# Second attention of a two-layer block on eight cores: key groups and query groups reordered over the engines

## The chip, the cores and the metric

The kernel runs as one program on the 8 cores of one Trainium2 chip (two dies of four cores). The metric is the device time of the slowest core, in microseconds (us). Each core computes the first layer for one batch element (256 tokens, so two cores do the same one) and the second layer for 128 of these tokens.

## The reference, cut to what matters

Two layers, each an attention and a feed-forward part on top of a residual. The change is in the attention of the second layer:

```python
q = (x @ wq).reshape(B, L, 16, 128);  k = (x @ wk).reshape(B, L, 4, 128)
v = (x @ wv).reshape(B, L, 4, 128)
q = rms_norm(q, q_norm_w);  k = rms_norm(k, k_norm_w)
k_ctx = rms_norm((h_ctx_kv @ wk_ctx).reshape(B, T, 4, 128), k_norm_w)
q = q * cos + rotate_half(q) * sin          # k likewise, k_ctx not
k_full = concat([k_ctx, k]);  v_full = concat([v_ctx, v])   # 256 context + 256 own keys
scores = einsum(q, k_full) / sqrt(128) + causal mask
out = softmax(scores) @ v_full;  return out @ wo
```

x is layer-normalised before it. There are 16 query heads and 4 key heads; a query group u is the four heads that share key head u.

## The kernel before, in words

The program is four blocks, one after the other, each with its own instruction streams per engine and a barrier of all engines at its end: first attention (L271), first feed-forward (L705), second attention (L954), second feed-forward (L1409). A barrier begins with a drain on each engine: it waits until that engine's work has ended. `keep_warm` (L82) issues matmuls of 512 columns on a constant tile whose result nobody reads.

Weights arrive as float32 and are split on POOL into two bf16 halves in place (`split_in_place`, L826), and each product is three bf16 matmuls. POOL does these splits for WVC, WKC, WK, WV, WQ, WO and WA in the first attention, in that order, each when its load has landed; the late weights follow in the second attention, behind the splits of keys and queries. The rope tables (`ropeK`, `ropeQ`) are loaded on SP's queue behind WQ and ahead of WO.

The second attention opens with these steps, and the order on each engine is written by hand:

- PE (from L1188): 7 `keep_warm` matmuls, the transposes of the normalised x (L1191), the key projection in two chunks cc of two key heads each (L1198; banks 2 and 3), the projection of query group 0 (L1205; group u in bank 4+u), the mean squares of both key chunks (L1221, matmuls of one column), query groups 1 and 2, the replication of the key scales over all partitions (L1227, one float32 matmul of 512 columns per chunk), the sums of squares of query groups 0 and 1 (L1213, one column), query group 3, the sums of groups 2 and 3, then the scores (L1248) and the mask (L1249). The scores of group 0 wait for both key chunks; their second head waits for the roots of the sums of all 16 heads. Then come the values (L1325), two heads of group 1, 7 `keep_warm` matmuls, and the loop over the groups with transposes of the weights (L1260) and the products with V (L1273).
- DVE (from L1061): the layer norm, the multiplication of the five rope tables by the norm weights (L1065), the low half of x (L1067). `turn_halves` (L952) multiplies the two swapped halves of the partitions by the sine table. Key chunk 0, then chunk 1, are turned out of PSUM into `ropeT` (L1071, L952) and the two parts added (L1076); `diagonals` (L878) forms the reciprocals (L882) and puts them on diagonals for both chunks (L884); then query group 0 is turned (L1083, L952), both key chunks are scaled (L1093), group 0 is added up (L1088), and group 1 is turned and added up. Then it takes the maxima of the scores.
- ACT (from L985): squares of the key chunks and of query groups, the root for the keys (L999), and for query groups 2 and 3 three copies out of PSUM into `QX` (L1003 to L1005), plain and with the halves swapped; then the root for the queries.
- POOL (from L960): the splits of the key chunks, of query groups 0 and 1, then `turn_queries` (L969) for groups 2 and 3: two multiplications by the tables (L972), an addition (L974), a split; then the late weights.

Of the kernel before, what the change touches and what calls it, by code (L numbers as in the profile page):

```python
# [12 lines left out]
P = 128  # L13
# [112 lines left out]
def setup(p):  # L126

    p.X = p.sb("X", [P, TB, D])
    p.XO = p.sb("XO", [P, D])
    p.identf = p.sb("identf", [P, P])  # L130
    p.identb = p.sb("identb", [P, P], BF16)
    p.eps = p.sb("eps", [P, 3])
    p.idle = p.sb("idle", [P, 1])
    p.warm = p.sb("warm", [P, 512], BF16)
    p.ones = p.sb("ones", [P, P])
    p.ones1 = p.ones[0:1, :]
    p.mean128 = p.sb("mean128", [P, P])
# [28 lines left out]
    p.split_done, p.out_stored = p.sems(p.top, "split_done out_stored")  # L166
# [62 lines left out]
def first_attention(p):  # L229
# [13 lines left out]
    with ExitStack() as c:  # L243
# [27 lines left out]
        with nc.Block() as block:  # L271
# [21 lines left out]
            def _(g):  # L293
# [44 lines left out]
                split_weights(p, g, "WVC WKC WK WV WQ WO WA")  # L338
# [342 lines left out]
def first_ffn(p):  # L681
# [3 lines left out]
    with ExitStack() as c:  # L685
# [19 lines left out]
        with nc.Block() as block:  # L705
# [72 lines left out]
            def _(pe):  # L778
# [100 lines left out]
def diagonals(p, v, rooted, inverted, done, n):  # L879

    v.wait_ge(rooted, n)
    v.reciprocal(p.krms[:, 1, :], p.krms[:, 0, :]).then_inc(inverted, 1)  # L882
    v.wait_ge(inverted, n)
    v.tensor_tensor(p.diag[:, :, :], p.identf[:, :].rearrange("p (o n) -> p o n", o=1).broadcast_to([P, 2 * KV1, P]),  # L884
                    p.krms[:, 1, :].rearrange("p (c o) -> p c o", o=1).broadcast_to([P, 2 * KV1, P]), ALU.mult).then_inc(done, 1)
# [24 lines left out]
def second_attention(p):  # L910
# [3 lines left out]
    with ExitStack() as c:  # L914
# [9 lines left out]
        QX = sb("QX", [P, 2, 2, CH])  # L924
# [4 lines left out]
        ON = sb("ON", [P, REP1, HD1])  # L929
# [24 lines left out]
        with nc.Block() as block:  # L954
# [5 lines left out]
            def _(g):  # L960
                for cc in range(2):
                    g.wait_ge(s_kt, cc + 1)
                    split_in_place(g, p.KT[:, 2 * cc:2 * cc + 2, T1:T1 + S, :]).then_inc(s_ktlo, 1)
                def queries(u):
                    g.wait_ge(s_qt, u + 1)
                    split_in_place(g, QT[:, REP1 * u:REP1 * u + REP1, :, :]).then_inc(s_qtlo, 1)

                def turn_queries(u):
                    late = Chain(g, s_late, 3 * (u - 2))  # L969
                    g.wait_ge(s_xq, u - 1)  # L970
                    for i, table in enumerate((CQ, SQ2)):
                        late.add(g.tensor_tensor(four(QX[:, u - 2, i, :]), four(QX[:, u - 2, i, :]), over(table, 4), ALU.mult))  # L972
                    late.wait()
                    late.link(g.tensor_tensor(words_f32(QT[:, REP1 * u:REP1 * u + REP1, :, :]), four(QX[:, u - 2, 0, :]), four(QX[:, u - 2, 1, :]), ALU.add))  # L974
                    split_in_place(g, QT[:, REP1 * u:REP1 * u + REP1, :, :]).then_inc(s_qtlo, 1)

                queries(0)
                queries(1)
                g.wait_ge(s_tab, 5)
# [5 lines left out]
            def _(act):  # L985
# [3 lines left out]
                for cc in range(2):  # L989
                    act.wait_ge(s_kp, cc + 1)  # L990
                    act.activation(sq[:, cc, :], bank[2 + cc][:, :], ACT.Square).then_inc(s_ksq, 1)

# [3 lines left out]

                squares(0)
                act.wait_ge(s_kms, 1)
                act.activation(p.krms[:, 0, :], bank[0][:, 0:2 * KV1], ACT.Sqrt, bias=p.eps[:, 2:3]).then_inc(s_krms, 1)  # L999
                for u in range(1, KV1):  # L1000
                    squares(u)
                    if u >= 2:
                        act.activation(QX[:, u - 2, 0, :], Qb(u)[:, :], ACT.Copy)  # L1003
                        act.activation(QX[0:HD1 // 2, u - 2, 1, :], Qb(u)[HD1 // 2:HD1, :], ACT.Copy)
                        act.activation(QX[HD1 // 2:HD1, u - 2, 1, :], Qb(u)[0:HD1 // 2, :], ACT.Copy).then_inc(s_xq, 1)  # L1005
# [51 lines left out]
            def _(v):  # L1057
# [4 lines left out]
                v.wait_ge(p.loaded["rope"], 32)  # L1062
                v.wait_ge(p.loaded["qkw"], 16)
# [4 lines left out]
                v.wait_ge(s_tab, 5)  # L1068
                for cc in range(2):
# [7 lines left out]
                diagonals(p, v, s_krms, s_kinv, s_kdiag, 1)  # L1077
                ch.wait()

                def rotate(u):  # L1080

                    v.wait_ge(s_qsq, u + 1)
                    ch.add(v.tensor_tensor(four(T[:, 0, 1 - u, :]), four(Qb(u)[:, :]), over(CQ, 4), ALU.mult))  # L1083
                    for ins in turn_halves(v, T[:, 1, 1 - u, :], Qb(u), SQ, 4):
                        ch.add(ins)

                def turn_queries(u):
                    v.tensor_tensor(words_f32(QT[:, REP1 * u:REP1 * u + REP1, :, :]), four(T[:, 0, 1 - u, :]), four(T[:, 1, 1 - u, :]), ALU.add).then_inc(s_qt, 1)  # L1088

                rotate(0)  # L1090
                for cc in range(2):
# [3 lines left out]
                turn_queries(0)  # L1095
                v.wait_ge(s_kt, 2)
                rotate(1)
                ch.wait()
                turn_queries(1)
# [86 lines left out]
            def _(pe):  # L1186
# [8 lines left out]
                for cc in range(2):  # L1195
# [4 lines left out]
                    mm.then_inc(s_kp, 1)  # L1200

# [13 lines left out]

                pe.wait_ge(p.split_done, p.HAVE["WQ"])
                queries(0)
                for cc in range(2):
                    pe.wait_ge(s_ksq, cc + 1)
                    for n in range(4):  # L1220
                        mm = pe.matmul(bank[0][:, 4 * cc + n:4 * cc + n + 1], sq[:, cc, n * P:(n + 1) * P], p.mean128[:, 0:1], start=True, stop=True)  # L1221
                mm.then_inc(s_kms, 1)
                queries(1)
                queries(2)
                pe.wait_ge(s_kdiag, 1)
                for cc in range(2):
                    pe.matmul(bank[cc][:, :], p.ones[:, :], p.diag[:, 4 * cc:4 * cc + 4, :], start=True, stop=True).then_inc(s_krep, 1)  # L1227
# [10 lines left out]
                def scores(u, h):  # L1238
# [6 lines left out]
                    if h % 2 == 0:  # L1245
                        pe.wait_ge(s_qtlo, u + 1)
# [16 lines left out]
                def product(u, k):  # L1263
# [4 lines left out]
                    if u == 0 and k == 0:  # L1268
                        pe.wait_ge(p.ctx_sems["vlo"], TB)
                        pe.wait_ge(s_xq, 1)  # L1270
# [38 lines left out]
                def output(u):  # L1309
                    pe.wait_ge(s_olo, u + 1)  # L1310
                    if u == 0:
                        pe.wait_ge(p.split_done, p.HAVE["WO"])
                        pe.wait_ge(s_xq, 2)
# [8 lines left out]
                for t in range(TB):  # L1322
                    pe.wait_ge(s_qt, t + 1)
# [5 lines left out]
                pe.wait_ge(s_xq, 2)  # L1329
# [439 lines left out]
```

## Time and profile before

| what | us |
|---|---|
| median of 3 runs | 211.12 (210.71 to 211.37) |
| the profiled execution, its own time | 212.25 |
| its span on its slowest core, core 1 | 210.5 |
| spans of the eight cores | 205.4 to 210.5 |

The profiled execution lies 1.13 above the median, and its time is 1.75 more than the span of its slowest core. The busy shares on core 1 are PE 88%, DVE 67%, ACT 45%, POOL 43%. A "granted clock" is the share of 2.4 GHz that TensorE was given: 1.00 is 2.4 GHz, 0.50 is 1.2 GHz. Where a timeline row has "xN", N instructions of one kind follow each other; the second column is the time from the start of the first to the end of the last. A float32 matmul is counted as two. In brackets stands the idle time ahead of the row and who ended it. The end of a matmul is modelled and overlaps the next one's start, so durations on PE are best taken from start to start.

### The profile page before, as it was taken

What the parts mean: (1) busy time and instruction counts of PE and PEld (TensorE: products, weight loads), DVE (VectorE), ACT (ScalarE), POOL (GpSimd) and SP (SyncE); (2) the same over time, 40 slices, a digit from 0 to 9 for tenths busy, and PEclk for the clock granted to TensorE, in tenths of its full rate; (3) what the DMA queues carried; (4) which work ended last, traced back from release to release, by engine and by line L of the source; (5) the groups of instructions that cost most, each with busy time, mean ns of one, the idle gap of its engine ahead of it and who ended that gap; (6) DMA issues with size and microseconds to landing.
All of it is one profiled execution on the core that took longest, in us unless ns stands there. A gap on an engine that the chain in (4) does not pass through costs nothing. (4 is left out here: it accounts for less than half of the span.)

```text
span 210.5 us, 3884 instructions; the slowest of 8 cores (205.4 to 210.5 us)
## 1 busy us (share of the span) xinstructions
PE 185.3 (88%) x1518; PEld 132.6 (63%) x1518; DVE 141.5 (67%) x316; ACT 95.7 (45%) x195; POOL 91.2 (43%) x105
## 2 busy tenths in 40 slices
PE   7069889999799979677899988999998999999994
PEld 2038665764547643337885466677875889888872
DVE  6266589685694779754998657758464761856663
ACT  3010359985535541512438656564626374322310
POOL 8995338797000300300058999999980000000000
PEclk9855899999999999859999999999999999999999
DMA  5899999960000000039999000000000000000000
GB/s 149 246 306 330 338 265 328 317 242 15 2 3 0 0 0 0 3 103 288 298 310 315 12 3 0 3 0 0 3 0 2 3 3 0 0 3 2 3 0 25
DMA packets 11608, 20.61 MB, mean 98 GB/s; under 512 B 1732, under 2 KB 7494, under 8 KB 11334
## 3 DMA queue, kind: packets, MB, share of 16 engines
q1 hardware_dynamic: 10374, 19.48, 29.5%
q10 hardware_dynamic: 928, 0.79, 1.3%
q0 software_dynamic: 288, 0.10, 0.4%
q8 instruction: 12, 0.20, 0.4%
q14 instruction: 6, 0.05, 0.1%
HBM read 20.33 MB, written 0.13 MB: 97 GB/s over the span
## 5 line engine op out<-in xcount | busy, mean ns | idle before, releaser
L826 POOL TENSOR_TENSOR kv_room<-kv_room 128x512 bf16<-128x512 f32 x6 | 6.6, 1118 | 52.2 <-POOLq L271 19.4
L463 DVE TENSOR_REDUCE NM<-pair 128x2 bf16<-128x512 f32 (+1 forms) x24 | 15.8, 688 | 5.8 <-PE pair L578 3.8
L1639 PE MATMUL d<-zm,WB 128*128 128x256 bf16 x168 | 19.3, 273 | 0.3 <-DVE zm L1513 0.3
L1639 PEld LDWEIGHTS d<-zm,WB 128*128 128x128 bf16 x168 | 16.3, 98 | 2.3 <-issue 0.5
L1016 ACT ACTIVATE E<-c,bias,rq 128x512 f32<-128x512 f32 x16 | 12.3, 774 | 4.9 <-DVE bias L1108 4.9
L1117 DVE TENSOR_TENSOR ropeT<-c,ropeT 128x512 bf16<-128x512 f32 x16 | 10.7, 685 | 5.6 <-ACT ropeT L1024 5.6
L826 POOL TENSOR_TENSOR WB<-WB 128x448 bf16<-128x448 f32 x16 | 14.3, 937 | 0.0
L1024 ACT ACTIVATE ropeT<-c 128x512 bf16<-128x512 f32 x16 | 9.2, 599 | 9.4 <-PE c L1260 9.4
L1248 PE MATMUL c<-kv_room,QT 128*128 128x512 bf16 x48 | 13.0, 387 | 0.1
L79 ACT ACT_TABLE_LOAD x8 | 10.3, 1283 | 3.6 <-issue 3.4
L1273 PE MATMUL c<-kv_room,ropeT 128*128 128x128 bf16 x144 | 10.1, 218 | 1.3 <-DVE ropeT L1117 1.2
L1273 PEld LDWEIGHTS c<-kv_room,ropeT 128*128 128x128 bf16 x144 | 8.9, 96 | 2.8 <-DVE ropeT L1117 1.8
L85 PE MATMUL pair<-warm 128*128 128x512 bf16 x31 | 9.4, 452 | 1.3 <-POOL warm L294 1.3
L1103 DVE TENSOR_REDUCE nm<-c 128x1 f32<-128x512 f32 x16 | 10.5, 680 | 0.1
L1654 PE MATMUL d<-WQ,WDA 128*128 128x256 bf16 x84 | 10.3, 272 | 0.0
L1260 PE MATMUL c<-identf,E 128*128 128x128 f32 x64 | 9.1, 273 | 0.0
L388 ACT ACTIVATE kv_room<-pair 128x512 f32<-128x512 f32 x15 | 8.0, 620 | 2.5 <-PE pair L602 2.5
L826 POOL TENSOR_TENSOR WQ<-WQ 128x4096 bf16<-128x4096 f32 x1 | 7.0, 7016 | 4.4 <-DMA WQ<-WQ_in 4.4
L1654 PEld LDWEIGHTS d<-WQ,WDA 128*128 128x128 bf16 x84 | 8.2, 97 | 1.0
L476 DVE CAST Qt<-pair 2x512 bf16<-2x512 f32 x8 | 5.6, 697 | 3.9 <-PE pair L592 3.8
L367 ACT ACTIVATE Qt<-pair,cols 99x512 bf16<-99x512 f32 x8 | 5.6, 708 | 5.4 <-PE pair L534 5.4
L580 PE MATMUL pair<-Km,Qt 99*128 99x512 bf16 x16 | 6.1, 380 | 1.7 <-DVE NM L463 1.7
(308 smaller groups left out, 480.5 us busy)
## 6 DMA issues: line engine op xcount, KB each, us to landing
WB<-WB_in SPq DMA_DIRECT2D x1, 3584.0 KB, 16.2
WQ<-WQ_in SPq DMA_DIRECT2D x1, 2048.0 KB, 16.1
WO<-WO_in SPq DMA_DIRECT2D x1, 2048.0 KB, 19.7
WG<-WG_in SPq DMA_DIRECT2D x1, 1792.0 KB, 15.2
WDA<-WDA_in SPq DMA_DIRECT2D x1, 1792.0 KB, 24.5
raw<-w12T_in SPq DMA_DIRECT2D x1, 1408.0 KB, 15.3
WA<-WA_in SPq DMA_DIRECT2D x1, 1024.0 KB, 22.5
WD<-WD_in SPq DMA_DIRECT2D x1, 896.0 KB, 19.6
```

Of the source, the lines that this page charges most:

```text
L79: act.activation(p.idle[:, :], p.eps[:, 0:1], function)
L85: pe.matmul(out, p.warm[:, 0:P], p.warm[:, :], start=True, stop=True)
L463: v.tensor_reduce(out, src, AX.X, ALU.max, negate=True).then_inc(s_fa, 1)
L826: return g.tensor_tensor(half(words, 1), words_f32(words), half(words, 0), ALU.subtract)
L1016: act.activation(E[:, u % 2, h, :], Sb(h)[:, :], ACT.Exp, bias=bias[:, u % 2, h:h + 1], scale=rq[:, 1, REP1 * u + h:REP1 * u + h + 1], acc ...
L1024: act.activation(PTs[:, i % 4, 0, :], turned(u, k)[:, :], ACT.Copy).then_inc(s_phi, 1)
L1103: ch.add(v.tensor_reduce(nm[:, u % 2, h:h + 1], Sb(h)[:, :], AX.X, ALU.max, negate=True))
L1117: v.tensor_tensor(PTs[:, i % 4, 1, :], turned(u, k)[:, :], PTs[:, i % 4, 0, :], ALU.subtract).then_inc(s_plo, 1)
L1248: pe.matmul(Sb(h)[:, :], half(QT[:, REP1 * u + h, :, :], x), half(p.KT[:, u, :, :], y), start=(i == 0), stop=False)
L1273: mm = pe.matmul(bank[6][:, h * P:(h + 1) * P], PTs[:, i % 4, x, h * P:(h + 1) * P], half(p.V[:, k, u * HD1:(u + 1) * HD1, :], y), start=( ...
L1639: mm = pe.matmul(lora(m, w), half(p.WB[:, w, t, m * P:(m + 1) * P, :], x), zm[:, y, w, t, :], start=(i == 0), stop=(i == 3 * ET1 - 1))
L1654: mm = pe.matmul(ranks(t), half(p.WDA[:, m, t * P:(t + 1) * P, :], x), HW[:, y, m, :], start=(m == 0 and i == 0), stop=(m == MT1 - 1 and i ...
```

## The change

1. The five rope tables are multiplied by the norm weights on POOL in the first attention, between the splits of WQ and WO; DVE only waits for them.
2. Six more `keep_warm` matmuls stand at PE's end of the first feed-forward.
3. PE's order becomes: key chunk 0, query group 0, means 0, key chunk 1, query group 1, scales 0, means 1, query group 2, sums 0 and 1, query group 3, scales 1, sums 2 and 3.
4. DVE's order becomes: turn chunk 0, diagonals 0, turn group 0 (into the free half of `E`), scale chunk 0, add up group 0, turn chunk 1, diagonals 1, scale chunk 1. Query group 1 is no longer DVE's.
5. ACT copies group 1 out of PSUM too, and takes the key root per chunk. POOL's order becomes: split chunk 0, split group 0, turn group 1, split chunk 1, turn group 2, turn group 3.
6. `QX` gets a third group, and `ON` moves into the room of the diagonals. The scores wait for the key split of their own chunk.

```diff
-                split_weights(p, g, "WVC WKC WK WV WQ WO WA")
+                split_weights(p, g, "WVC WKC WK WV WQ")
+                g.wait_ge(p.loaded["rope"], 32)
+                g.wait_ge(p.loaded["qkw"], 16)
+                for table, w in ((p.ropeK[:, 0, :], 1), (p.ropeK[:, 1, :], 1), (p.ropeQ[:, 0, :], 0), (p.ropeQ[:, 1, :], 0), (p.ropeQ[:, 2, :], 2)):
+                    g.tensor_scalar(table, table, p.qkw[:, w:w + 1], None, ALU.mult).then_inc(p.tables, 1)
+                split_weights(p, g, "WO WA")
...
+                keep_warm(p, pe, G[0][:, 0:512], 6)
...
-                queries(0)
-                queries(1)
-                g.wait_ge(s_tab, 5)
-                turn_queries(2)
+                keys(0)
+                g.wait_ge(s_qt, 1)
+                split_in_place(g, QT[:, 0:REP1, :, :]).then_inc(s_qtlo, 1)
+                g.wait_ge(p.tables, 5)
+                turn_queries(1)
+                keys(1)
+                turn_queries(2)
                 turn_queries(3)
...
+                key_squares(0)
                 squares(0)
+                key_roots(0)
+                key_squares(1)
+                squares(1)
+                out_of_bank(1)
+                key_roots(1)
+                for u in (2, 3):
                     squares(u)
+                    out_of_bank(u)
...
-                for table, w in ((CK, 1), (SK, 1), (CQ, 0), (SQ, 0), (SQ2, 2)):
-                    v.tensor_scalar(table, table, p.qkw[:, w:w + 1], None, ALU.mult).then_inc(s_tab, 1)
+                v.wait_ge(p.tables, 5)
...
+                rotate_keys(0)
+                diagonals(p, v, s_krms, s_kinv, s_kdiag, 1, slice(0, KV1))
+                ch.wait()
+                v.wait_ge(s_qsq, 1)
+                ch.add(v.tensor_tensor(four(QR[:, 0, :]), four(Qb(0)[:, :]), over(CQ, 4), ALU.mult))
+                for ins in turn_halves(v, QR[:, 1, :], Qb(0), SQ, 4):
+                    ch.add(ins)
+                scale_keys(0)
+                v.tensor_tensor(words_f32(QT[:, 0:REP1, :, :]), four(QR[:, 0, :]), four(QR[:, 1, :]), ALU.add).then_inc(s_qt, 1)
+                rotate_keys(1)
+                diagonals(p, v, s_krms, s_kinv, s_kdiag, 2, slice(KV1, 2 * KV1))
+                scale_keys(1)
...
+                own_keys(0)
                 pe.wait_ge(p.split_done, p.HAVE["WQ"])
                 queries(0)
+                key_means(0)
+                own_keys(1)
                 queries(1)
+                key_scales(0)
+                key_means(1)
                 queries(2)
-                pe.wait_ge(s_krot, 4)
+                pe.wait_ge(s_krot, 2)
                 sums(0)
                 sums(1)
                 queries(3)
+                key_scales(1)
                 sums(2)
                 sums(3)
-                pe.wait_ge(s_ktlo, 2)
...
                     if h % 2 == 0:
+                        pe.wait_ge(s_ktlo, u // 2 + 1)
                         pe.wait_ge(s_qtlo, u + 1)
```

## Rows read from the trace of the kernel before

**Rows 1.** Span and mean granted clock of the slowest core.
```profile
core 1: 210.5 us, clock 0.951
```
**Rows 2.** Timeline of PE on core 1, opening of the second attention.
```profile
95.78 2.78 PE L1198 MATMUL c<-hT,WK 128*128 128x256 bf16 x24 [1.50 <-DVE hT L1067]
98.40 1.54 PE L1205 MATMUL c<-hT,WQ 128*128 128x128 bf16 x24
99.77 1.90 PE L1221 MATMUL c<-mean,room 128*128 128x1 f32 x16
101.53 2.91 PE L1205 MATMUL c<-hT,WQ 128*128 128x128 bf16 x48
105.04 1.98 PE L1227 MATMUL c<-kv_room,ones 128*128 128x512 f32 x4 [0.60 <-DVE kv_room L884]
106.86 1.84 PE L1213 MATMUL c<-ones,room 128*128 128x1 f32 x16
...
109.94 1.90 PE L1213 MATMUL c<-ones,room 128*128 128x1 f32 x16
111.70 0.84 PE L1248 MATMUL c<-kv_room,QT 128*128 128x512 bf16 x3
...
112.79 0.85 PE L1248 MATMUL c<-kv_room,QT 128*128 128x512 bf16 x3
...
119.44 1.67 PE L85 MATMUL c<-warm 128*128 128x512 bf16 x7
```
**Rows 3.** Timeline of DVE on core 1, the same stretch.
```profile
97.99 0.69 DVE L1071 TENSOR_TENSOR ropeT<-c,ropeK 128x512 f32<-128x512 f32 x1 [2.35 <-ACT room L991]
...
100.76 0.68 DVE L1071 TENSOR_TENSOR ropeT<-c,ropeK 128x512 f32<-128x512 f32 x1
...
103.53 0.20 DVE L882 RECIPROCAL krms<-krms 128x8 f32<-128x8 f32 x1
103.76 1.23 DVE L884 TENSOR_TENSOR kv_room<-identf,krms 128x1024 f32<-128x1024 f32 x1
104.91 0.68 DVE L1083 TENSOR_TENSOR ropeT<-c,ropeQ 128x512 f32<-128x512 f32 x1
...
107.06 1.28 DVE L1093 TENSOR_TENSOR kv_room<-ropeT,c 128x512 f32<-128x512 f32 x2
108.26 1.15 DVE L1088 TENSOR_TENSOR QT<-ropeT 128x512 f32<-128x512 f32 x1
...
111.49 0.69 DVE L1088 TENSOR_TENSOR QT<-ropeT 128x512 f32<-128x512 f32 x1
```
**Rows 4.** Timeline of POOL on core 1, first attention and second.
```profile
40.91 7.02 POOL L826 TENSOR_TENSOR WO<-WO 128x4096 bf16<-128x4096 f32 x1 [1.33 <-DMA WO<-WO_in]
...
107.83 2.49 POOL L826 TENSOR_TENSOR kv_room<-kv_room 128x512 bf16<-128x512 f32 x2 [19.37 <-DVE kv_room L1093]
...
113.26 2.53 POOL L972 TENSOR_TENSOR QX<-QX,ropeQ 128x512 f32<-128x512 f32 x2
```
**Rows 5.** Timelines on core 0 around the barrier: PE, then DVE.
```profile
85.54 1.80 PE L811 MATMUL pair<-W,h2T 128*128 128x256 bf16 x12 [0.34 <-ACT h2T L728]
88.64 1.67 PE L85 MATMUL c<-warm 128*128 128x512 bf16 x7 [1.31 <-PEq L705]
...
92.41 2.78 PE L1198 MATMUL c<-hT,WK 128*128 128x256 bf16 x24 [1.50 <-DVE hT L1067]
```
```profile
87.89 0.43 DVE L775 BATCH_NORM_STATS2 ln_stats<-X 128x6 f32<-128x256 f32 x1
```
**Rows 6.** PE on core 1 around the same barrier.
```profile
86.57 2.41 PE L811 MATMUL pair<-W,h2T 128*128 128x256 bf16 x12 [0.34 <-ACT h2T L728]
90.28 3.14 PE L85 MATMUL c<-warm 128*128 128x512 bf16 x7 [1.30 <-PEq L705]
```
**Rows 7.** Core 1 by stretch; the last three columns: granted clock, DMA share, GB/s.
```profile
88.00:92.00 4.00, 2.70 (x10) 0.89 (x8) 2.68 (x10) 1.01 (x3) 0.46 (x1) 0.50 0.00 0
```
**Rows 8.** Core 2 by stretch, the same columns.
```profile
108.00:112.00 4.00, 3.78 (x17) 1.84 (x18) 2.66 (x5) 3.17 (x6) 3.05 (x4) 0.74 1.00 300
```

More of the change, by code:

```diff
@@ L165, in setup @@
     p.loaded = dict(zip(names, p.sems(p.top, " ".join("in_" + n for n in names))))
-    p.split_done, p.out_stored = p.sems(p.top, "split_done out_stored")
+    p.split_done, p.out_stored, p.tables = p.sems(p.top, "split_done out_stored tables")
     p.HAVE = {n: i + 1 for i, n in enumerate(EARLY + [n for n, *_ in LATE_PIECES])}
@@ L876, in context_roots, with diagonals @@
     act.activation(p.krms[:, 0, :], p.pair[1][:, 0:2 * KV1], ACT.Sqrt, bias=p.eps[:, 2:3]).then_inc(p.ctx_sems["rms"], 1)
-def diagonals(p, v, rooted, inverted, done, n):
+def diagonals(p, v, rooted, inverted, done, n, cols=slice(0, 2 * KV1)):
+    count = cols.stop - cols.start
     v.wait_ge(rooted, n)
-    v.reciprocal(p.krms[:, 1, :], p.krms[:, 0, :]).then_inc(inverted, 1)
+    v.reciprocal(p.krms[:, 1, cols], p.krms[:, 0, cols]).then_inc(inverted, 1)
     v.wait_ge(inverted, n)
-    v.tensor_tensor(p.diag[:, :, :], p.identf[:, :].rearrange("p (o n) -> p o n", o=1).broadcast_to([P, 2 * KV1, P]),
-                    p.krms[:, 1, :].rearrange("p (c o) -> p c o", o=1).broadcast_to([P, 2 * KV1, P]), ALU.mult).then_inc(done, 1)
+    v.tensor_tensor(p.diag[:, cols, :], p.identf[:, :].rearrange("p (o n) -> p o n", o=1).broadcast_to([P, count, P]),
+                    p.krms[:, 1, cols].rearrange("p (c o) -> p c o", o=1).broadcast_to([P, count, P]), ALU.mult).then_inc(done, 1)
 def context_scales(p, pe, c, out):
@@ L960, in _, with keys, turn_queries @@
             def _(g):
-                for cc in range(2):
+                def keys(cc):
                     g.wait_ge(s_kt, cc + 1)
                     split_in_place(g, p.KT[:, 2 * cc:2 * cc + 2, T1:T1 + S, :]).then_inc(s_ktlo, 1)
-                def queries(u):
-                    g.wait_ge(s_qt, u + 1)
-                    split_in_place(g, QT[:, REP1 * u:REP1 * u + REP1, :, :]).then_inc(s_qtlo, 1)
[L968 to L975, printed above, removed]
-                queries(0)
-                queries(1)
-                g.wait_ge(s_tab, 5)
+                def turn_queries(u):
+                    late = Chain(g, s_late, 3 * (u - 1))
+                    g.wait_ge(s_xq, u)
+                    for i, table in enumerate((CQ, SQ2)):
+                        late.add(g.tensor_tensor(four(QX[:, u - 1, i, :]), four(QX[:, u - 1, i, :]), over(table, 4), ALU.mult))
+                    late.wait()
+                    late.link(g.tensor_tensor(words_f32(QT[:, REP1 * u:REP1 * u + REP1, :, :]), four(QX[:, u - 1, 0, :]), four(QX[:, u - 1, 1, :]), ALU.add))
+                    split_in_place(g, QT[:, REP1 * u:REP1 * u + REP1, :, :]).then_inc(s_qtlo, 1)
+                keys(0)
[4 more added lines that the diff above has]
+                keys(1)
                 turn_queries(2)
@@ L988, in _, with key_squares, key_roots @@
                 act.activation(hT[:, 0, :, :], bank[0][:, :].rearrange("p (k n) -> p k n", k=KD), ACT.Copy).then_inc(s_hhi, 1)
-                for cc in range(2):
+                def key_squares(cc):
                     act.wait_ge(s_kp, cc + 1)
                     act.activation(sq[:, cc, :], bank[2 + cc][:, :], ACT.Square).then_inc(s_ksq, 1)
+                def key_roots(cc):
+                    act.wait_ge(s_kms, cc + 1)
+                    act.activation(p.krms[:, 0, KV1 * cc:KV1 * cc + KV1], bank[cc][:, 0:KV1], ACT.Sqrt, bias=p.eps[:, 2:3]).then_inc(s_krms, 1)
                 def squares(u):
@@ L995, in squares, with out_of_bank @@
                     act.activation(room[:, (2 + u) % 4, :], Qb(u)[:, :], ACT.Square).then_inc(s_qsq, 1)
-                squares(0)
-                act.wait_ge(s_kms, 1)
-                act.activation(p.krms[:, 0, :], bank[0][:, 0:2 * KV1], ACT.Sqrt, bias=p.eps[:, 2:3]).then_inc(s_krms, 1)
-                for u in range(1, KV1):
+                def out_of_bank(u):
+                    act.activation(QX[:, u - 1, 0, :], Qb(u)[:, :], ACT.Copy)
+                    act.activation(QX[0:HD1 // 2, u - 1, 1, :], Qb(u)[HD1 // 2:HD1, :], ACT.Copy)
+                    act.activation(QX[HD1 // 2:HD1, u - 1, 1, :], Qb(u)[0:HD1 // 2, :], ACT.Copy).then_inc(s_xq, 1)
+                key_squares(0)
+                squares(0)
+                key_roots(0)
[4 more added lines that the diff above has]
+                for u in (2, 3):
                     squares(u)
[L1002 to L1005, printed above, removed]
+                    out_of_bank(u)
                 act.wait_ge(s_qss, KV1)
@@ L1076, in _, with scale_keys @@
                     ch.add(v.tensor_tensor(T[:, cc, 0, :], T[:, cc, 0, :], T[:, cc, 1, :], ALU.add))
[L1077 to L1091, printed above, removed]
+                def scale_keys(cc):
+                    ch.wait()
                     v.wait_ge(s_krep, cc + 1)
                     v.tensor_tensor(words_f32(p.KT[:, 2 * cc:2 * cc + 2, T1:T1 + S, :]), two(T[:, cc, 0, :]), two(bank[cc][:, :]), ALU.mult).then_inc(s_kt, 1)
+                rotate_keys(0)
+                diagonals(p, v, s_krms, s_kinv, s_kdiag, 1, slice(0, KV1))
                 ch.wait()
[L1095 to L1099, printed above, removed]
+                v.wait_ge(s_qsq, 1)
[7 more added lines that the diff above has]
+                scale_keys(1)
                 def peak(u, h):
@@ L1194, in _, with own_keys @@
                 pe.wait_ge(s_hlo, 1)
-                for cc in range(2):
+                def own_keys(cc):
                     for gi in range(2):
@@ L1200, in _, with key_means, key_scales @@
                     mm.then_inc(s_kp, 1)
+                def key_means(cc):
+                    pe.wait_ge(s_ksq, cc + 1)
+                    for n in range(4):
+                        mm = pe.matmul(bank[cc][:, n:n + 1], sq[:, cc, n * P:(n + 1) * P], p.mean128[:, 0:1], start=True, stop=True)
+                    mm.then_inc(s_kms, 1)
+                def key_scales(cc):
+                    pe.wait_ge(s_kdiag, cc + 1)
+                    pe.matmul(bank[cc][:, :], p.ones[:, :], p.diag[:, 4 * cc:4 * cc + 4, :], start=True, stop=True).then_inc(s_krep, 1)
                 def queries(u):
@@ L1322, in _ @@
                 for t in range(TB):
-                    pe.wait_ge(s_qt, t + 1)
+                    if t == 0:
+                        pe.wait_ge(s_qt, 1)
+                    else:
+                        pe.wait_ge(s_xq, 1)
                     for i, (x, w, k) in enumerate(UPD):
```

24 lines of the change are left out of this document (7 added, 17 removed).

## The prediction

> **What bounds the kernel now.** I read the cores first: core 1 is the slowest at 210.5 with a mean granted clock of 0.951 [rows 1], and the quickest needs 205.4. The stretch by stretch view says why part of that is so: on core 1 the granted clock is 0.50 from 88 to 92 (1.2 GHz) [rows 7], where core 0 runs at 2.4 GHz; the same seven filler matmuls take 3.14 there and 1.67 on core 0 [rows 5, 6]. From 95.78 on core 1 is at full clock, and the timelines of PE and DVE can be read as a schedule. The reader is to see two queues that are both nearly full in the opening of the second attention. PE goes from 95.78 to the first scores at 111.70 with one bracket of idle time worth speaking of, 0.60 for the diagonals [rows 2]; DVE goes from 97.99 to 112.18 (111.49 + 0.69) without a pause [rows 3]. After it PE stays full up to its own filler at 119.44 [rows 2]. So what counts is when the score pipeline starts, and I take the second head's scores, at 112.79, as the mark.
>
> **Tables.** Five small operations leave DVE. They lay between the layer norm and the low half of x. DVE's next operation waits for PE's transposes and ACT's copy, which run beside them, so they are covered already: gain 0. If that cover were gone they would give back their own time, 896 columns in all, about 1.2 by the 0.69 of an addition of 512 [rows 3]. On POOL they go into the hole of 1.33 ahead of WO's split [rows 4]. POOL's price for them is not shown; by its multiplications (2.53/2 = 1.27 for 512 columns [rows 4]) the 896 columns in all are 2.2 us at most, so WO is ready some 0.9 later, near 49 instead of 48, against a first use after 120. Cost 0, and at least 60 us of cover.
>
> **Six fillers ahead of the barrier.** On core 0 PE's last product ends at 87.34 and DVE's last operation at 88.32 (87.89 + 0.43); both queues go on at 88.64, 0.32 after the later of them [rows 5]. A filler costs about 0.22 from start to start (seven lie in 1.67 with a tail of 0.17). Six, issued behind the last product at about 87.2, end near 88.64. The drain waits for them, so the next block starts at 88.96 instead of 88.64: **+0.32** at full clock. What they cover, PE's idle 1.31, has no other use there. At 1.2 GHz (core 1) a filler is 0.43 (3.14 over seven, less tail), the six end near 91.5, and the block would start at 91.86 instead of 90.28: +1.58. Against that, core 1 lost 2.34 in this stretch against core 0: from the last products to the key projection it needs 95.78 - 86.57 = 9.21, core 0 6.87 (its projection starts 92.41). If the busier PE makes the clock return by the time the next block starts, the key projection would come as much as 1.4 earlier. Price on such a core: -1.4 to +1.6. I take +0.32, since most cores show full clock here.
>
> **The opening, PE.** Prices from start to start [rows 2]: a key chunk 1.31 (98.40 - 95.78 over 2), a query group 1.37, the means of a chunk 0.88 (101.53 - 99.77 over 2), the scales of a chunk 0.91 (106.86 - 105.04 over 2), two groups of sums 1.76 (111.70 - 109.94). The new order: 95.78 chunk 0, 97.09 group 0, 98.46 means 0, 99.34 chunk 1, 100.65 group 1, 102.02 scales 0, 102.93 means 1, 103.81 group 2, 105.18 sums 0 and 1, 106.94 group 3, 108.31 ready for scales 1. The same work without a hole would put the first scores at 110.98.
>
> **The opening, DVE.** Prices from start to start [rows 3]: turning a chunk 2.77 (100.76 - 97.99), of it 0.61 for the addition; reciprocal 0.23; the diagonals of both chunks 1.15, of one 0.62 (512 columns fewer); turning a query group without its addition 2.15 (107.06 - 104.91); scaling a chunk 0.60. The addition of the query group is the same operation on the same shape twice: 0.69 with POOL idle, 1.15 while POOL splits keys (108.26 lies in 107.83 to 110.32) [rows 3, 4]. Operations that read PSUM show no such difference. So two SBUF inputs beside a busy POOL cost 0.46 more in 512 columns. The GPSIMD Engine Reference of the Trainium skill, section Key points, says that GpSimd shares its SBUF interfaces with VectorE and contends with instructions that have two SBUF inputs: the trace agrees with 1.15 against 0.69, and the rule speaks against this change, as it puts POOL to work earlier.
>
> New order: 97.99 turn chunk 0, 100.76 reciprocal, 100.99 diagonals 0, 101.61 turn group 0, 103.76 scale chunk 0 (its scales are there since 103), 104.36 add up group 0, now beside POOL's key split: 1.07, 105.43 turn chunk 1. Its addition starts at 107.59. POOL by then has split chunk 0 (1.25, from 104.5) and group 0 (1.1, from 105.8) and turns group 1 from 106.9 for about 5 us (2.53 for two multiplications, 1.27 for the addition, 1.1 for the split). So this addition costs 1.07 too, and the diagonals, which read the identity and the reciprocals from SBUF, 0.62 + 0.46 = 1.08; whether they pay is not shown, bounds 0.62 and 1.08, and I take 1.08 as the nearest operation does pay. 108.66 reciprocal, 108.89 diagonals 1, done 110.0. **PE stands from 108.31 to 110.05.** Then scales 1 to 110.96, sums 2 and 3 to 112.72, first scores 112.72. The second head follows 0.8 later (a head is three matmuls of 512 columns and one of 256, three and a half fillers of 0.22; before, it waited for the roots and came 1.09 later): 113.52 instead of 112.79, **+0.73**. The second head's wait for the roots is over at about 113.1. Without any of the three surcharges the diagonals are done at 108.6 and the second head comes at 112.1: -0.68; with no stall at all at 111.78: -1.01. These are the bounds, -1.01 to +0.73; more than +0.73 needs a surcharge on operations that read PSUM, which the rows exclude.
>
> Query group 1 costs DVE nothing now (2.15 + 0.6 saved, already in the chain), ACT three copies of 512 columns, under 0.7 each, behind which the root of chunk 1 waits (ACT gets to it at about 104.9, needed at 108.66). POOL gets to group 2 at about 113.2, as before (113.26), so the late weights start where they did. The wait for key split 2 moves to group 2's scores and is long over there. The values of the second half wait for copies of group 1 (104.6) instead of DVE's addition; both early. Behind the mark everything shifts with PE, which has no hole up to 119.44 [rows 2].
>
> **Sum.** 0 + 0.32 + 0.73 = +1.05. The profiled execution (212.25) would become 213.3 by it, if its core 1 paid the same; against the median of 211.12, which lies 1.13 lower, 212.2. I take off 0.1 for the slowest core, whose clock can only gain on average, and forecast 212.1.
>
> **Rivals.**
> (a) *The surcharge does not bite* on the key addition and the diagonals: then 0.32 - 0.68 = -0.36, 210.8, no change that can be told. For it: only one pair of rows shows the surcharge, and one side of it lies beside a split, not a multiplication. Against it: both POOL operations read SBUF all the time. 20%.
> (b) *Faster, by the clock at the barrier.* The time is that of the slowest core, and there the fall to 1.2 GHz cost 2.34. If the fillers bring the clock back before the next block, -1.4 replaces +0.32: with +0.73 this is -0.7, 210.4, and with (a) on top 209.0. It decides if the core that ends last is mostly one that falls here. For it: the granted clock of 0.50 and core 1 as the slowest. Against it: the fall came at about 87.5, before the place of the fillers, and core 2 has its fall elsewhere [rows 8]. TensorE: Matmul & The Clock Gate of the Trainium skill, section on the HAM clock gate, says the throttled state is the default and activity releases it: by that rule (b) is what happens on core 1; rows 6 and 7 agree that the clock was low after an idle PE. 26%.
> (c) *A new fall.* PE's stall of 1.8 is followed after scales 1 by one-column sums of 1.76; core 2 fell to a mean of 0.74 in this very place [rows 8]. That row alone is 4 x 0.26 = 1.0 us of lost clock, and the low clock runs on behind it. If the thinner stretch makes that the rule, I take 1.5 more: 213.7. 8%.
> (d) The change does as it says but all is hidden, 211.1: PE and DVE are both full there, so 4%.
>
> **How the numbers follow.** The forecast has 42%. A measurement of this kernel can tell about 0.3%, or 0.63 us, from no change: below 210.5 is faster, above 211.75 slower. Faster: (b) and little of (a): 0.27. Same: most of (a), (d), and the weak side of the forecast: 0.28. Slower: the rest, 0.45. The range goes from 210.0 (between (b) alone and (b) with (a)) to 213.4 (forecast with a low clock at the barrier); the forecast's own range is 211.6 to 212.8.
>
> **What would show it.** Right: PE idle of 1.5 to 1.9 ahead of the second L1227 (the scales of chunk 1), released by the diagonals; the key addition and the diagonals of chunk 1 at about 1.15 each on DVE; the barrier on an undisturbed core about 0.3 later behind the last product; from the key projection to the second head's scores 17.7 instead of 17.0. Wrong: additions at 0.69 and a stall under 0.5, or first scores less than 15.9 behind the start of the key projection; or no core with 1.2 GHz near the barrier and a smaller spread of the cores. The opening is 97.99 to 112.18 on DVE before; if it ends after 111.9 then nothing was won there.

## The result and the profile after

The changed kernel takes 215.8 us (214.93 to 216.17), the kernel before 211.12: 1.0243 times as long, 95% interval 1.0195 to 1.029 (the two medians alone give 1.022). The forecast was 212.1 with 210.0 to 213.4. It was slower, as forecast, but by 4.7 instead of 1.0; whether the true loss is above or below 2% the interval leaves open. Ratios leave out slow executions, in which one die shows a lower clock or the time is over 1.5% above the kernel's fastest, but the profiles of the kernel before (212.25), late_dve and late_17_six were taken in such ones, so stages are read core by core.

The cores of the changed kernel, three of eight (span, mean granted clock):

```profile
core 0: 211.9 us, clock 0.952
...
core 5: 213.1 us, clock 0.944
...
core 7: 209.5 us, clock 0.992
```

In the profile before, six cores ended at 205.4 to 207.1 and the slowest, core 1, at 210.5 [rows 1]. Now seven of eight are at 211.8 to 213.1. To see where, I cut each core's timeline of PE at four points: start of the last products of the first feed-forward (before L811, after L816), start of the key projection, start of the values (before L1325, after L1346), start of the second feed-forward.

| us from start to start | before | after |
|---|---|---|
| last products to key projection | 6.86 on seven cores, 9.21 on core 1 | 7.33 on seven, 8.86 on core 4 |
| key projection to values | 19.38 on seven, 20.99 on core 2 | 22.02 on core 7, 23.64 on four, 25.28 on three |
| values to second feed-forward | 45.45 to 45.48 | 45.44 to 45.49 |

The last line says that nothing between the opening and the second feed-forward gives or takes anything, and from the start of the values to the end of the span every core needs 95.3 to 95.4 in both kernels. The time ahead of the last products is the same on average too (85.14 before, 85.16 after). All is in the first two lines, and most of it in the second.

PE on core 5 of the changed kernel, the opening (it answers to [rows 2]):

```profile
103.64 1.54 PE L1225 MATMUL c<-hT,WQ 128*128 128x128 bf16 x24
107.14 1.89 PE L1220 MATMUL c<-kv_room,ones 128*128 128x512 f32 x2 [1.97 <-DVE kv_room L891]
108.83 3.41 PE L1233 MATMUL c<-ones,room 128*128 128x1 f32 x16
112.10 1.44 PE L1266 MATMUL c<-kv_room,QT 128*128 128x512 bf16 x3
...
113.55 1.49 PE L1266 MATMUL c<-kv_room,QT 128*128 128x512 bf16 x3
```

The stall is where it was forecast: behind query group 3, for the diagonals of key chunk 1, 1.97 long. But look at what follows. The scales take 1.69 from start to start where one chunk had 0.91, two groups of sums take 3.27 instead of 1.76, a head of scores 1.45 instead of 0.80. The stretch by stretch view of the same core (granted clock third from the end) says what that is:

```profile
104.00:108.00 4.00, 2.03 (x23) 1.34 (x21) 3.06 (x3) 2.64 (x5) 3.92 (x3) 0.92 0.97 311
108.00:112.00 4.00, 4.00 (x18) 3.48 (x17) 0.69 (x1) 0.00 (x0) 3.34 (x4) 0.50 0.96 283
112.00:116.00 4.00, 4.00 (x13) 1.62 (x13) 1.64 (x3) 1.76 (x3) 3.84 (x5) 0.50 0.20 70
116.00:120.00 4.00, 4.00 (x17) 1.68 (x16) 2.13 (x7) 2.24 (x6) 3.84 (x4) 0.80 0.01 2
```

After the stall the clock is 0.50, 1.2 GHz, for some nine us, and PE, which is busy in all of it, is the engine that sets the pace. All eight cores show such a fall between 104 and 120; before, only core 2 did [rows 8]. When it falls differs: on core 5 the scales already run slow, on core 7 the scales take 1.12 and only the scores are slow, and core 7 loses least.

DVE on the same core (it answers to [rows 3]), and POOL beside it:

```profile
101.04 0.68 DVE L1106 TENSOR_TENSOR QT<-E 128x512 f32<-128x512 f32 x1
...
103.80 1.61 DVE L1091 TENSOR_TENSOR ropeT<-ropeT 128x512 f32<-128x512 f32 x1
105.54 1.55 DVE L891 TENSOR_TENSOR kv_room<-identf,krms 128x512 f32<-128x512 f32 x1
```

```profile
101.20 1.43 POOL L832 TENSOR_TENSOR kv_room<-kv_room 128x512 bf16<-128x512 f32 x1 [14.08 <-DVE kv_room L1096]
...
103.58 2.96 POOL L977 TENSOR_TENSOR QX<-QX,ropeQ 128x512 f32<-128x512 f32 x2
106.62 1.59 POOL L979 TENSOR_TENSOR QT<-QX 128x512 f32<-128x512 f32 x1
```

The key addition and the diagonals lie beside POOL's multiplications and addition and take 1.61 and 1.55. POOL's own work gets longer too: 1.59 where the addition otherwise takes 1.27. The addition of the query group, beside POOL's key split, took 0.68, and there POOL alone paid (1.43 instead of 1.04). DVE's durations are the same on all eight cores.

The barrier on core 7, PE and then DVE (it answers to [rows 5]):

```profile
84.81 1.80 PE L816 MATMUL pair<-W,h2T 128*128 128x256 bf16 x12 [0.34 <-ACT h2T L733]
86.54 1.47 PE L85 MATMUL pair<-warm 128*128 128x512 bf16 x6
88.31 1.67 PE L85 MATMUL c<-warm 128*128 128x512 bf16 x7 [0.30 <-PEq L710]
```

```profile
88.30 0.25 DVE L92 BATCH_NORM_AGGREGATE ln_mv<-ln_stats 128x2 f32<-128x6 f32 x2 [0.71 <-PEq L710]
```

The six fillers end at 88.01, and both engines go on 0.30 later: the drain waited for the fillers. DVE's idle time ahead of it grew from 0.32 to 0.71.

### The profile page after: what moved, and what is told of

Same layout as the page of the kernel before. It is cut to its first block and busy times, and to the rows that moved or that the text cites. A ratio compares the mean times of both kernels' runs of the same rounds, so it can differ in the third digit from the quotient of the medians.

```text
span 213.1 us, 3903 instructions; the slowest of 8 cores (209.5 to 213.1 us)
## 1 busy us (share of the span) xinstructions
PE 189.4 (89%) x1524; PEld 134.2 (63%) x1524; DVE 137.8 (65%) x309; ACT 97.6 (46%) x199; POOL 99.1 (46%) x113
## 5 line engine op out<-in xcount | busy, mean ns | idle before, releaser
L1266 PE MATMUL c<-kv_room,QT 128*128 128x512 bf16 x48 | 15.5, 444 | 0.0
L85 PE MATMUL pair<-warm 128*128 128x512 bf16 x37 | 11.1, 448 | 1.3 <-POOL warm L294 1.3
L1266 PEld LDWEIGHTS c<-kv_room,QT 128*128 128x128 bf16 x48 | 5.3, 112 | 4.9 <-issue 2.0
L977 POOL TENSOR_TENSOR QX<-QX,ropeQ 128x512 f32<-128x512 f32 x6 | 7.9, 1342 | 0.0
```

The source lines that it names most:

```text
L85: pe.matmul(out, p.warm[:, 0:P], p.warm[:, :], start=True, stop=True)
L1266: pe.matmul(Sb(h)[:, :], half(QT[:, REP1 * u + h, :, :], x), half(p.KT[:, u, :, :], y), start=(i == 0), stop=False)
```

## The experiments

Theory A: the stall takes the clock away from the work behind it, and this is most of the loss. Theory B: the stall comes from POOL slowing DVE, not from the order. The rivals stand in the expectations. All ratios are to the kernel before measured beside each run, with 95% intervals. Its medians there were 210.6 (experiments 1, 2 and 5), 210.56 (3, 4, 6 and late_no_six) and 210.88 (late_17, late_17_six), against the 211.12 from which the expectations were reckoned; so the ratios can be compared with each other, and the times only after allowing for up to 0.6.

**1. The stall filled** (stall_filled).

```diff
                 queries(3)
+                pe.wait_ge(s_qt, 1)
+                keep_warm(p, pe, bank[4][:, :], 9)
                 key_scales(1)
```

> The changed kernel with 9 fillers in PE's stall ahead of the scales of key chunk 1 (PE stood 2.15 us there; 9 fillers are 1.95). Theory A, that the idle PE in the stall makes the clock fall in the sums and scores behind it: the fillers keep 2.4 GHz on most cores, from the key projection to the values (L1346) all cores need about 20.4 us (before 19.4, changed 22.0 to 25.3), and the time is 212.0 to 213.0. Rival, that the one-column sums or the power of the whole die bring the clock down whatever stands ahead of them: the granted clock is still 0.50 between 108 and 114 on most cores, and the time stays 215 to 216.5.

211.17 us, ratio 1.0041 (1.0015 to 1.0067). From the key projection to the values all eight cores need 20.39 to 20.41. PE on core 0, and the stretches of the same core:

```profile
104.71 1.54 PE L1225 MATMUL c<-hT,WQ 128*128 128x128 bf16 x24
106.09 2.10 PE L85 MATMUL c<-warm 128*128 128x512 bf16 x9
108.22 1.12 PE L1220 MATMUL c<-kv_room,ones 128*128 128x512 f32 x2
109.19 1.84 PE L1233 MATMUL c<-ones,room 128*128 128x1 f32 x16
110.89 0.84 PE L1268 MATMUL c<-kv_room,QT 128*128 128x512 bf16 x3
```

```profile
108.00:112.00 4.00, 3.97 (x25) 2.77 (x25) 1.16 (x4) 1.49 (x3) 3.92 (x4) 1.00 0.98 311
112.00:116.00 4.00, 4.00 (x21) 1.83 (x19) 3.37 (x9) 2.88 (x7) 3.84 (x4) 1.00 0.72 262
```

The scales begin as late as before (3.51 behind the start of query group 3, in the changed kernel 3.50), nothing useful was added, and of the 2.43% by which the changed kernel was slower 2.02 are back. The granted clock is 1.00 where it was 0.50. Theory A holds, its rival is out. The time lies below the 212.0 that was expected, but so does the kernel before beside it: 1.0041 of 211.12 is 212.0. At full clock the new order with its stall costs 20.40 - 19.38 = 1.02 against the old one. That is the stall less what the order gains; experiment 2 parts the two.

**2. POOL kept off DVE** (pool_late).

```diff
                 g.wait_ge(p.tables, 5)
+                g.wait_ge(s_kdiag, 2)
                 turn_queries(1)
```

> The changed kernel, but POOL waits for the diagonals of key chunk 1 before it turns query group 1. Theory B, that the stall is made by POOL slowing DVE's operations with two SBUF inputs (the key addition took 1.61 and the diagonals 1.55, against 0.69 each with POOL idle, 1.8 in all): both return to 0.69, PE's stall shrinks from 2.15 to about 0.3, from the key projection to the values it is 18.6 to 18.8 on every core (before 19.4), and the time falls to 210.0 to 211.5, near or under the kernel before. Rival, that the order itself makes DVE late: additions and diagonals get quicker by less than half, a stall over 1.2 stays, 213 to 215. POOL's late weights start about 1 us later in both, which should cost nothing.

210.87 us, ratio 1.0011 (0.9991 to 1.0032). On seven cores 18.62 from the key projection to the values, 0.76 less than before. Core 2 fell and took 20.24, so the "every core" of the expectation was missed by one; it had fallen at the barrier too (8.85) and was the slowest, 208.9. DVE, then PE, on core 4:

```profile
101.93 0.69 DVE L1092 TENSOR_TENSOR ropeT<-ropeT 128x512 f32<-128x512 f32 x1
...
102.74 0.69 DVE L891 TENSOR_TENSOR kv_room<-identf,krms 128x512 f32<-128x512 f32 x1
```

```profile
101.77 1.54 PE L1226 MATMUL c<-hT,WQ 128*128 128x128 bf16 x24
103.49 1.12 PE L1221 MATMUL c<-kv_room,ones 128*128 128x512 f32 x2 [0.19 <-DVE kv_room L891]
```

Both operations are back at 0.69 and the stall is 0.19. Theory B holds: one wait on POOL's queue takes 20.40 - 18.62 = 1.78 of waiting out of the stage at full clock, and with it the fall on seven of eight cores. In this stage the new order is then 0.76 shorter than the old; in the time of the slowest core no gain can be told. On core 4 POOL's late weights began 28.75 behind the key projection instead of 27.60 in the changed kernel, and what follows the start of the values still takes 95.3.

**3. A stall without POOL** (late_dve): the kernel of 2 with needless work on DVE.

```diff
                 rotate_keys(1)
+                for _ in range(3):
+                    ch.wait()
+                    ch.add(v.tensor_copy(T[:, 0, 1, :], bank[3][:, :]))
                 diagonals(p, v, s_krms, s_kinv, s_kdiag, 2, slice(KV1, 2 * KV1))
```

> The kernel of pool_late with three needless copies out of PSUM on DVE ahead of the diagonals of key chunk 1 (about 0.7 us each). Here POOL slows nothing, and PE's stall is made by hand: 0.2 + 2.1 = 2.3 us, as in the changed kernel. Theory A, that the stall itself is the trigger of the clock's fall: most cores at 0.50 between 106 and 114, from the key projection to the values 22.3 to 25.5 on them, time 214.5 to 216. Rival, that the fall needs POOL's work or the slowed DVE (power or ports) and not the stall: all cores at full clock with 18.6 + 2.1 = 20.7, time 212.5 to 213.

216.58 us, ratio 1.0316 (1.0253 to 1.038). Three cores took 22.39 to 22.41 and five 25.46 to 25.67, where 20.7 would be full clock by the expectation's sum. The fall is on both dies (core 2 is one of the five, cores 0, 1 and 3 are the three). The time is above the 214.5 to 216 that was expected. Core 7, DVE and then PE:

```profile
104.28 2.14 DVE L1111 COPY ropeT<-c 128x512 f32<-128x512 f32 x3
...
106.55 0.69 DVE L891 TENSOR_TENSOR kv_room<-identf,krms 128x512 f32<-128x512 f32 x1
```

```profile
107.29 1.97 PE L1224 MATMUL c<-kv_room,ones 128*128 128x512 f32 x2 [2.36 <-DVE kv_room L891]
109.05 3.41 PE L1237 MATMUL c<-ones,room 128*128 128x1 f32 x16
```

DVE runs at its full speed here and is late by hand; PE stands 2.36 and the clock is gone as in the changed kernel. So a stall of this length in this place brings the fall whoever causes it: 1.97 did (POOL), 2.36 did (needless copies), 0.19 did so on one core of eight. Lengths in between were not tried.

**4. The sums into the stall** (sums_first): the changed kernel, POOL as it was.

```diff
                 queries(3)
-                key_scales(1)
                 sums(2)
                 sums(3)
+                key_scales(1)
```

> The changed kernel with the sums of query groups 2 and 3 ahead of the scales of key chunk 1, so that PE does one-column matmuls for 1.76 us where it stood for 2.15. POOL's surcharge on DVE stays. If only an idle queue counts for the clock: no fall, from the key projection to the values about 19.8, time 211.3 to 212.2. If one-column matmuls are as good as idle for the clock: the fall stays on several cores (0.50 between 108 and 114), those take 21.5 to 23.5, time 213 to 215.

214.75 us, ratio 1.0203 (1.0137 to 1.0268). Three cores 19.87, two 21.48, three 22.56 to 22.59. PE on core 2:

```profile
104.83 1.90 PE L1233 MATMUL c<-ones,room 128*128 128x1 f32 x16
106.96 2.05 PE L1220 MATMUL c<-kv_room,ones 128*128 128x512 f32 x2 [0.23 <-DVE kv_room L891]
110.02 1.44 PE L1266 MATMUL c<-kv_room,QT 128*128 128x512 bf16 x3 [1.01 <-POOL QT L832]
```

Core 7 shows the other kind of fall:

```profile
105.22 1.13 PE L1220 MATMUL c<-kv_room,ones 128*128 128x512 f32 x2 [0.23 <-DVE kv_room L891]
107.35 1.11 PE L1266 MATMUL c<-kv_room,QT 128*128 128x512 bf16 x3 [1.01 <-issue]
...
108.47 1.49 PE L1266 MATMUL c<-kv_room,QT 128*128 128x512 bf16 x3
```

On cores 2, 3 and 6 the queue has no hole of more than 0.23 until the scales are slow already (2.05, 1.57 and 1.59 instead of 1.12). The engine was busy by the profile, with matmuls of one column, and the clock fell all the same. On cores 0 and 7 the scales run at full clock (1.13) and the low clock comes behind the hole of about 1.0 ahead of the scores; there that hole can be the cause, though cores 1, 4 and 5 have it too and did not fall. So the second answer of the expectation holds in part: sums in place of the stall did not protect the clock as the nine fillers did. That one-column matmuls are near to idle for the clock is not shown by this. The old order has the same run of sums, group 3 and sums without a hole, and with it 1 core of 24 fell in the opening (before, before_six, before_tables).

The wait of 1.01 behind the scales of core 2 is put down to a split on POOL that had ended by then; the scores also wait for DVE to scale key chunk 1, and it did that from 109.12 to 109.81, behind PE's scales. So part of what the sums gave by moving comes back as this wait.

**5. The fillers at the barrier** (before_six, no_six).

```diff
                     mm.then_inc(s_y, 1)
+                keep_warm(p, pe, G[0][:, 0:512], 6)
```

in the kernel before, and the same line taken out of the changed one.

> The kernel before with the six fillers alone. Later barrier alone: +0.3 to +0.5, 211.4 to 211.6. If the fillers bring the clock back earlier on the core that ends last, as my rival had it: 209.5 to 210.7, with no core at 0.50 between 88 and 96. Theory A expects no clock fall at 108 to 116 beyond the odd core, as PE has no stall in the opening.

> The changed kernel without the six fillers at the end of the first feed-forward. If their price is the later barrier alone: from the last products to the key projection 6.87 us instead of 7.33 on cores at full clock, the time 0.3 to 0.5 less, 215.3 to 215.5. If they protect the clock: more cores with 0.50 between 84 and 96 than the one of eight, and a time equal to or above 215.8. Theory A says the fall behind the stall stays on all cores in both cases.

In the kernel before: 210.06 us, ratio 1.0001 (0.9969 to 1.0033). The +0.3 to +0.5 that was expected for the later barrier would still lie in this interval, but the run doesn't show it. Taken out of the changed one: 215.26, 1.0207 (1.0176 to 1.0237), against 1.0243 with them, within their intervals. There all eight cores need 23.63 to 23.65 from the key projection to the values, so the fall behind the stall doesn't come from the six fillers. The stage tells more than the time, from the last products to the key projection:

| | full clock | a core that falls there | cores that fell |
|---|---|---|---|
| before | 6.86 | 9.21 | 1 of 8 |
| before with six | 7.26 | 8.80 | 3 of 8 |
| changed without six | 6.93 | 9.32 | 3 of 8 |
| changed | 7.33 | 8.86 | 1 of 8 |

They cost 0.40 where the clock is full and give 0.41 to 0.46 back where it has fallen. They don't keep it from falling, as it falls before their place: over all profiles of this document with 13 fillers in the first feed-forward 7 of 48 cores fell there with the six, 6 of 32 without. In the time it is a draw.

**6. The tables alone** (before_tables): the five multiplications moved to POOL's queue in the kernel before.

```diff
-                split_weights(p, g, "WVC WKC WK WV WQ WO WA")
+                split_weights(p, g, "WVC WKC WK WV WQ")
...
+                split_weights(p, g, "WO WA")
```

> The kernel before with the tables multiplied on POOL in the first attention. All theories: no change in the opening, 0.998 to 1.002 of the kernel before, from the last products to the key projection 6.87 to 6.93, since DVE waits for ACT's copy behind the tables. POOL's split of WO starts about 1 us later and nobody waits for it. If POOL's extra work slows DVE's maxima in the first attention, the time is up to 1 us more.

210.49 us, ratio 0.9968 (0.9929 to 1.0006), just under the 0.998 that was expected, with an interval that takes it in; 6.86 on the seven cores at full clock, 19.38 to the values on all. No change that the runs can tell.

**7. Only the good part** (late_no_six, late_17, late_17_six): the order with POOL's wait of 2, without the six fillers; then also with 17 instead of 13 fillers in the first feed-forward, where PE stood 1.00 for DVE (with 17 this wait is gone and nothing starts later); then this with the six.

```diff
-                keep_warm(p, pe, G[0][:, 0:512], 13)
+                keep_warm(p, pe, G[0][:, 0:512], 17)
```

> The kernel of pool_late without the six fillers. On cores at full clock: from the last products to the key projection 6.93 instead of 7.33, from there to the values 18.62 (before 19.38): 0.7 less than the kernel before. On a core whose clock falls at the barrier 9.3 instead of 8.85. Theory: the two cancel on the slowest core, so 209.9 to 210.8, between 0.995 and 1.001 of the kernel before, and not clearly different from pool_late (1.001). Rival, that the fillers only cost: 0.995 or less.

> The kernel of late_no_six with 17 instead of 13 fillers in the first feed-forward, where PE stood 1.00 us for DVE ahead of its transposes; four more are 0.86 at full clock. If the clock falls at the barrier because of the thin stretch ahead of it, no core shows 0.50 between 84 and 96 any more, 6.93 from the last products to the key projection on all cores; the slowest core then has its fall elsewhere, 209.3 to 210.3, ratio to the kernel before 0.993 to 0.998. If the idle 1.3 us at the barrier is what counts, one core in four to eight still falls there (9.3) and the ratio stays 0.998 to 1.002.

> The kernel of pool_late with 17 instead of 13 fillers, so both the thin stretch and the barrier are filled. No fall between 84 and 96 on any core in either theory; 7.33 from the last products to the key projection everywhere. 209.8 to 210.8, ratio 0.995 to 1.000. If it is quicker than late_17, the six fillers at the barrier are worth their 0.4 us.

| | us | ratio | last products to key projection |
|---|---|---|---|
| late_no_six | 210.5 | 1.0 (0.9965 to 1.0036) | 6.93, one core 9.32 |
| late_17 | 210.24 | 0.9962 (0.9933 to 0.9992) | 6.93 to 6.94 on all |
| late_17_six | 209.5 | 0.9949 (0.9916 to 0.9983) | 7.32 to 7.33 on all |

late_no_six is 0.7 shorter on a core that loses no clock and no quicker on the whole: the slowest core decides, in its profile core 2 (208.8, with 9.32 here) and core 5 (208.2, with 20.24 from the key projection to the values). With 17 fillers no core of 16 fell at the barrier in the two profiles, against 13 of 80 with 13 fillers in ten. But two of those ten (late_dve, sums_first) show no such fall either, and at 13 in 80 sixteen cores without one would come by chance in about 6% of cases (an estimate that takes the cores as independent). It speaks for the thin stretch ahead of the last products as the cause of that fall and doesn't show it. late_17 and late_17_six are 0.4 and 0.5% quicker than the kernel before, with intervals that only just leave 1 out; the second came out a little under the 209.8 and 0.995 that were expected. Whether the six are worth having beside the 17 the intervals don't tell.

## Why the prediction was wrong, point by point

- **Tables: 0.** Right, by experiment 6.
- **Fillers: +0.32.** Right in kind, measured +0.40 (7.26 against 6.86). The bounds for a fallen core were -1.4 to +1.6 (the sum never says how -1.4 comes about), measured -0.41 and -0.46. Rival (b), faster by the clock at the barrier (26%), was right that the clock comes back earlier (0.93 from 88 to 92 on core 4 of the changed kernel, 0.50 in rows 7) and wrong in its size, and for the slowest core it did not decide.
- **PE's order.** Right: at full clock the pitches are those that were taken from the rows, and 3.50 from the start of query group 3 to the scales of chunk 1 compare with 1.37 + 1.74 = 3.11 forecast.
- **DVE's surcharge: mis-sized, and put in one wrong place.** I took 0.46 from a single pair of rows for three operations, as if it were a fixed price. Measured: 0 for the query addition beside a split (0.68), 0.92 for the key addition beside multiplications (1.61), 0.86 for the diagonals (1.55). In sum 1.78 instead of 1.38, and the whole effect on the opening at full clock is +1.02 (experiment 1) instead of +0.73. The bound "more than +0.73 needs a surcharge on operations that read PSUM" was wrong for the same reason: none of those paid, the two others paid twice the price. It is a wait for POOL's instruction, as the last section shows from the rows, so its length hangs on when the two start. Rival (a), no surcharge (20%), is out. The rule of the Trainium skill in the GPSIMD Engine Reference, Key points, that I cited against the change was right in direction (beside the query addition it was POOL that paid), and taking POOL away gave all of it back (experiment 2).
- **The step that failed is the price of the stall.** "PE stands from 108.31 to 110.05" was costed at its own length, as if PE's work behind it kept its pace. On all eight cores it did not: 22.02, 23.64 or 25.28 instead of 20.4, which is 1.6 to 4.9 us more. I had this as rival (c), in the right place and with the right cause, with 8% and 1.5 us. I had a row for it, core 2's 0.74 in the very stretch [rows 8], and read it as one core's bad luck. That was the mistake: one core in eight fell with a thin stretch of 1.76 us of one-column sums behind a busy PE; with a stall of 2 us right ahead of it all of them fall. Of the cores in this document 24 of 24 fell with the stall (after, no_six, late_dve), none of 8 with the stall filled, and 4 of 56 in the seven kernels that have neither this stall nor the sums moved. The same assumption stands in the sum, where I took off 0.1 for a slowest core "whose clock can only gain on average", and none of my signs of being right asked for the clock behind the stall: PE idle of 1.97, 18.04 from the key projection to the second head at full clock (111.67 - 93.63 on core 0 of experiment 1; 17.7 forecast) and +0.40 at the barrier all came near, and the time was still far off. And since the time is that of the slowest of eight cores, the dearest case counts (25.28), not the mean.
- **The sum.** At full clock +0.40 + 1.02 = 1.4, against 1.05 forecast. The rest of what the opening lost is clock. The slowest cores of the two profiled executions differ by 2.6 (213.1 and 210.5): +5.90 from the key projection to the values, -1.88 from the last products to the key projection, where core 1 had fallen before, and -1.34 ahead of them, where core 1 was late. The profiled execution before lay 1.13 above its median and the one after 0.87 under its own, which makes 4.7 between the medians. TensorE: Matmul & The Clock Gate of the Trainium skill, section HAM oscillation, describes waits that let the clock fall, so that the work behind each wait starts slow. Rows of the changed kernel agree on core 5 (0.50 behind 1.97 of idle); on core 7 the scales behind the same wait still took 1.12 and the low clock came after them. I used that page of the Trainium skill only where it helped the change.

## What to carry to other kernels

A stall of TensorE, where it is the busiest engine, has two prices: its length, and the lower clock that may follow it, here worth 1.6 to 4.9 us on a core. Where a change opens one, look for matmuls with few columns next to it and for a core that already falls there, and take the fall as the likely case. When work is moved to POOL, ask which DVE operations with two SBUF inputs will run beside it; here a single wait that moves POOL's work behind them was worth 2.3% (1.0243 to 1.0011), more than the new order by itself gave in any run. And if a stall can't be avoided, a filler that waits for nothing late is nearly free (3.51 instead of 3.50 to the scales in experiment 1).

## What the runs showed of the hardware

The surcharge between DVE and POOL falls on either engine. In the rows it falls on the instruction that started second, and an addition of DVE that started second ends some 0.55 behind the POOL instruction that had started first. Core 1 before: POOL's first split runs from 107.83 to 108.87 at its usual 1.04; DVE's addition starts at 108.26 and ends at 109.41, 0.54 behind that split; POOL's second split, which starts at 108.83, takes 1.49. Core 5 after:

```profile
103.58 1.27 POOL L977 TENSOR_TENSOR QX<-QX,ropeQ 128x512 f32<-128x512 f32 x1
104.83 1.71 POOL L977 TENSOR_TENSOR QX<-QX,ropeQ 128x512 f32<-128x512 f32 x1
```

The first multiplication is undisturbed and ends at 104.85; DVE's addition, begun at 103.80, ends at 105.41, 0.56 behind it. The second multiplication pays 0.44 and ends at 106.54; the diagonals, begun at 105.54, end at 107.09, 0.55 behind it. The query addition (101.04) had started ahead of the key split (101.20): it took 0.68 and the split paid. No run here shifts the starts on purpose to test this.

The losses by the clock come in steps in the changed kernel: 1.62, 3.24 and 4.88 us above 20.4. In experiment 4 they were 1.61 and 2.7 above 19.87, the latter on cores where the low clock lies partly over a wait. And a timeline that shows PE without a hole of more than 0.23 does not say that the clock will hold: on three of eight cores of experiment 4 it fell behind such a stretch, which was filled with one-column matmuls.
